# Expert choices in halves, tile one-hots on GpSimd and ScalarE, and a split combine at the end of a two-layer kernel

**Profiler page.** How to read it: one execution, slowest core, us unless ns; L and a number is a source line. 1 busy time by engine, 2 the same in 40 slices (tenths; PEclk the granted TensorE clock), 3 DMA queues, 4 the chain that set the end, 5 groups by cost and what they waited for, 6 DMA issues and landing times.

```text
span 552.5 us, 9828 instructions
## 1 busy us (share of the span) xinstructions
PE 511.5 (93%) x2951; PEld 393.0 (71%) x2951; DVE 358.2 (65%) x1042; ACT 312.7 (57%) x737; POOL 295.2 (53%) x225
## 2 busy tenths in 40 slices
PE   7998999989899999999999999999977989899981
PEld 6556778879678788788788888888755445465561
DVE  6698835728568366566486383433576979997643
ACT  1224266777786676775776765756422358475520
POOL 1002366787678467475676676743130065888860
PEclk9799999999999999999999999999999899999996
DMA  7981457997999767488586697762675022756677
GB/s 241 356 286 41 138 131 162 225 247 191 322 224 274 191 151 175 109 188 182 120 187 147 141 212 153 178 131 30 171 236 183 1 66 58 102 90 99 89 87 229
DMA packets 87395, 90.41 MB, mean 164 GB/s; under 512 B 26768, under 2 KB 75344, under 8 KB 86960
## 3 DMA queue, kind: packets, MB, share of 16 engines
q1 hardware_dynamic: 66720, 61.50, 38.4%
q0 software_dynamic: 19584, 27.24, 28.4%
q10 hardware_dynamic: 1040, 1.05, 0.6%
HBM read 65.32 MB, written 22.60 MB: 159 GB/s over the span
## 4 chain that ended last, share of the span: by engine, by line
PE 63%; DVE 9%; issue 9%; DMA 8%; ACT 6%; POOL 5%; SPq 0%; POOLq 0%; ACTq 0%; DVEq 0%
PE bank L971 12%; PE bank L567 9%; PE bank L980 6%; PE bank L979 6%; DMA expert_sums<-expert_weights,token_of_slot 4%; PE bank L559 4%; PE bank L524 4%; PE bank L492 3%; PE bank L961 3%; POOL tiles L1173 3%; PE bank L576 3%; POOL expert_sums L1180 2%; PE bank L512 2%; PE bank L542 2%; ACT normed L641 2%
## 5 line engine op out<-in xcount | busy, mean ns | idle before, releaser
L941 POOL DMA_INDIRECT expert_sums<-expert_weights,token_of_slot x79 | 128.2, 1623 | 57.3 <-ACT expert_weights L1003 30.6
L933 POOL DMA_INDIRECT expert_weights<-normed_x,token_of_slot x79 | 87.7, 1110 | 110.3 <-DVE token_of_slot L373 49.0
L971 PE MATMUL bank<-expert_weights 128*88 128x128 f32 x632 | 82.6, 273 | 0.4 <-ACT expert_weights L996 0.4
L971 PEld LDWEIGHTS bank<-expert_weights 128*88 128x88 f32 x632 | 72.8, 156 | 1.6 <-issue 1.3
L567 PE MATMUL bank<-out_weights,expert_weights 128*128 128x256 f32 x256 | 59.9, 380 | 2.6 <-DVE residual L830 1.8
L1180 POOL DMA_INDIRECT expert_sums<-expert_weights,token_of_slot x23 | 46.4, 2019 | 13.7 <-issue 5.6
L567 PEld LDWEIGHTS bank<-out_weights,expert_weights 128*128 128x128 f32 x256 | 46.5, 190 | 9.4 <-issue 2.6
L787 DVE SCALAR_TENSOR_TENSOR expert_weights<-bank,blocks_valid 128x64 f32<-128x64 f32 x32 | 7.2, 224 | 63.1 <-ACT expert_weights L655 63.1
L979 PE MATMUL bank<-expert_weights 88*128 88x256 f32 x158 | 47.1, 379 | 0.0
L980 PE MATMUL bank<-expert_weights 89*128 89x256 f32 x158 | 47.1, 379 | 0.0
L1003 ACT ACTIVATE expert_weights<-bank,chosen_bf 128x256 f32<-128x256 f32 x79 | 37.7, 477 | 16.4 <-PE bank L980 16.0
(11 more groups left out here) (283 smaller groups left out, 1071.0 us busy)
## 6 DMA issues: line engine op xcount, KB each, us to landing
expert_weights<-experts_out SPq DMA_DIRECT2D x79, 192.8 KB, 3.5
expert_weights<-experts_in SPq DMA_DIRECT2D x79, 176.0 KB, 3.7
expert_weights<-L_ffn_wi SPq DMA_DIRECT2D x32, 128.0 KB
expert_weights<-w_comp SPq DMA_DIRECT2D x1, 2048.0 KB, 12.1
expert_weights<-fold_g SPq DMA_DIRECT2D x1, 2048.0 KB, 14.5
expert_sums<-zeros SPq DMA_DIRECT2D x2, 1024.0 KB, 13.5
expert_weights<-L_ffn_wo SPq DMA_DIRECT2D x16, 128.0 KB
normed<-expert_sums SPq DMA_DIRECT2D x2, 1024.0 KB, 6.7
```

The source lines that it names most:

```text
L933: nc.gpsimd.indirect_dma_start(xt0[g % 4], None, xn0, bass.IndirectOffsetOnAxis(ap=MAP[:, g:g + 1], axis=0)).then_inc(gathered[g % 4], 16)
L941: nc.gpsimd.indirect_dma_start(sums0[g % 2], bass.IndirectOffsetOnAxis(ap=MAP[:, g:g + 1], axis=0), yt0[g % 4], None, compute_op=ALU.add). ...
L971: ins = nc.tensor.matmul(ps[5][0:DHB, c * P:(c + 1) * P], w[:, k * DH + c * DHB:k * DH + (c + 1) * DHB], xT0[g % NXT][:, k * P:(k + 1) * P ...
```

**Starting point.**

- time, median of 3 runs: 557.43 us (556.4 to 557.67)
- profiled execution, its own time: 554.29 us
- its span: 552.5 us
- busy: PE, DVE, ACT, POOL: 511.5, 358.2, 312.7, 295.2 us
- chain that ended last, by engine: PE 63%, DVE 9%, issue 9%, DMA 8%, ACT 6%, POOL 5%
- granted TensorE clock, mean: 0.983 of full speed

**Reference program.**

```python
xn = _layernorm(x)
x = x + _L0_attn_ref(xn, ...) + _L0_ffn_ref(xn, ...)
xn = _layernorm(x)
x = x + _L1_attn_ref(xn, ...) + _L1_ffn_ref(xn, ...)
...
# _L0_ffn_ref: 2 shared experts, 32 routed ones, the best 6 for each token
logits = flat @ router_w + router_b
topk_p, topk_i = jax.lax.top_k(jax.nn.softmax(logits), 6)
topk_p = topk_p / jnp.sum(topk_p, axis=-1, keepdims=True)
...
# _L0_attn_ref: 16 heads, window of 64, and keys of blocks of 16 tokens
ck = rmsnorm(h.reshape(b, nb, 16 * 256) @ W_comp, k_norm_w)
...
# _L1_ffn_ref: 8 experts, the best 2 for each token, silu(x @ wi_0) * (x @ wi_1) @ wo
# _L1_attn_ref: q and k turned by rope, normed, features sin and cos of q @ R.T, heads meet within a token, then Wo
```

**Modification.** In the first layer the logits of tiles 0 to 3 and 4 to 7 go to two banks, each with its own signal; the first shared matmul group stands between them, and the choices (`choose_dve`) are made for each half. The running sum over tiles leaves VectorE: `rank_pe` adds each tile's choices to all later ones by a matmul over a broadcast. Of the one-hots in the first layer VectorE makes only `ma`; `mt` is a difference from GpSimd, squared on ScalarE and made a one-hot by Relu(token - token * square). The block keys' matmuls are accumulated in two row groups of a bank, one for each half of the contraction, and VectorE adds the two. In the second layer the first `rope_qk` comes ahead of the last values and logits, and the one-hot of places is made and used in two halves. At the end each of the two loads of the sums is cut in four, and the attention's projection is added ahead of both.

```diff
-        def route_dve(dve, st, E, K, layer):
+        def choose_dve(dve, st, E, K, layer, tiles):
             ONEH, PROD, LOGIT, CUM = route_room(layer)
             lg, tp, ti = v3(LOGIT[:, 0:NT * E], NT), v3(TOP[:, :], NT), v3(TOPI[:, :], NT)
-            tf, g3 = v3(TOPF[:, :], NT), v3(GATE[:, 0:NT * K], NT)
+            tf, lo, hi = v3(TOPF[:, :], NT), tiles[0], tiles[-1] + 1
             oh = ONEH[:, 0:NT * K * E].rearrange("p (t k e) -> p t k e", t=NT, k=K)
-            pr = PROD[:, 0:NT * K * E].rearrange("p (t k e) -> p t k e", t=NT, k=K)
-            for t in range(NT):
+            for t in tiles:
                 st(nc.vector.max(tp[:, t, :], lg[:, t, :]))
             st.wait()
-            for t in range(NT):
+            for t in tiles:
                 st(nc.vector.max_index(ti[:, t, :], tp[:, t, :], lg[:, t, :]))
             st.wait()
-            st.link(nc.vector.tensor_copy(TOPF[:, :], TOPI[:, :]))
-            for t in range(NT):
+            st.link(nc.vector.tensor_copy(tf[:, lo:hi, :], ti[:, lo:hi, :]))
+            for t in tiles:
                 st(nc.vector.tensor_tensor(oh[:, t], bc(IOTA[:, 0:E].unsqueeze(1), [P, K, E]),
                                            bc(tf[:, t, 0:K].unsqueeze(2), [P, K, E]), ALU.is_equal))
             st.wait()
-            st.link(nc.vector.tensor_reduce(v3(CUM[:, 0:NT * E], NT),
-                                            ONEH[:, 0:NT * K * E].rearrange("p (t k e) -> p t e k", t=NT, k=K),
+            st.link(nc.vector.tensor_reduce(v3(CUM[:, 0:NT * E], NT)[:, lo:hi, :],
+                                            ONEH[:, lo * K * E:hi * K * E].rearrange("p (t k e) -> p t e k", t=hi - lo, k=K),
                                             AX, ALU.add))
-            st(nc.vector.tensor_copy(MASKB[:, 0:NT * E], CUM[:, 0:NT * E]))
-
-            st.link(nc.vector.memset(CUMB[:, 0:E], 0.0))
-            for t in range(1, NT):
-                st.link(nc.vector.tensor_tensor(CUM[:, t * E:(t + 1) * E], CUM[:, (t - 1) * E:t * E],
-                                                CUM[:, t * E:(t + 1) * E], ALU.add))
-            nc.vector.tensor_copy(CUMB[:, E:(NT + 1) * E], CUM[:, 0:NT * E]).then_inc(chosen, 1)
+
+        def route_dve(dve, st, E, K, layer):
+            CUM, g3, tp = route_room(layer)[3], v3(GATE[:, 0:NT * K], NT), v3(TOP[:, :], NT)
+            st.link(nc.vector.memset(MASKB[:, NT * E:(NT + 1) * E], 0.0))
+            nc.vector.tensor_copy(MASKB[:, 0:NT * E], CUM[:, 0:NT * E]).then_inc(chosen, 1)
             nc.vector.tensor_tensor(g3, tp[:, :, 0:K], bc(tp[:, :, 0:1], [P, NT, K]), ALU.subtract).then_inc(gates_sub, 1)
...
+            nc.vector.tensor_scalar(MTILE, MTILE, MAGIC, -MAGIC, ALU.add, ALU.add).then_inc(map_t, 1)
+            dve.wait_ge(map_t, 1)
             st.link(nc.vector.scalar_tensor_tensor(out=v3(MPOS, NT), in0=v3(MTILE, NT), scalar=-float(P), in1=slots, op0=ALU.mult, op1=ALU.add))
         def map_dve(dve, t):
             k = slice(t * K0, (t + 1) * K0)
             if t >= 2:
-                dve.wait_ge(map_c, t - 1)
                 dve.wait_ge(map_ps, t - 1)
-            nc.vector.tensor_tensor(v3(mt[t % 2], K0), bc(IOTA[:, 0:NT0].unsqueeze(1), [P, K0, NT0]),
-                                    bc(MTILE[:, k].unsqueeze(2), [P, K0, NT0]), ALU.is_equal).then_inc(map_b, 1)
             nc.vector.tensor_tensor(v3(ma[t % 2], K0), bc(IOTA[:, :].unsqueeze(1), [P, K0, P]),
                                     bc(MPOS[:, k].unsqueeze(2), [P, K0, P]), ALU.is_equal).then_inc(map_a, 1)
+        def map_pool(pool, t):
+            if t >= 2:
+                pool.wait_ge(map_c, t - 1)
+            nc.gpsimd.tensor_tensor(v3(mt[t % 2], K0), bc(IOTA[:, 0:NT0].unsqueeze(1), [P, K0, NT0]),
+                                    bc(MTILE[:, t * K0:(t + 1) * K0].unsqueeze(2), [P, K0, NT0]), ALU.subtract).then_inc(map_b, 1)
+
         def map_act(act, t):
+
             act.wait_ge(map_b, t + 1)
+            nc.scalar.activation(mt[t % 2], mt[t % 2], ACT.Square).then_inc(map_q, 1)
+            act.wait_ge(map_q, t + 1)
             if t >= 2:
                 act.wait_ge(map_ps, t - 1)
-            nc.scalar.activation(mb[t % 2], mt[t % 2], ACT.Copy, scale=TOK[:, t:t + 1]).then_inc(map_c, 1)
+            nc.scalar.activation(mb[t % 2], mt[t % 2], ACT.Relu, scale=TOK[:, NT + 1 + t:NT + 2 + t], bias=TOK[:, t:t + 1]).then_inc(map_c, 1)
         def map_pe(pe, t):
             pe.wait_ge(map_a, t + 1)
...
         def rank_pe(pe, E, bank, layer):
             pe.wait_ge(chosen, layer + 1)
+            nc.tensor.matmul(bank[:, 0:(NT + 1) * E], BEFOREB[:, :], MASKB[:, 0:(NT + 1) * E], start=True, stop=False)
             for t in range(NT):
-                nc.tensor.matmul(bank[:, t * E:(t + 1) * E], BEFOREB[:, :], MASKB[:, t * E:(t + 1) * E],
-                                 start=True, stop=False)
-                nc.tensor.matmul(bank[:, t * E:(t + 1) * E], ONESB[:, :], CUMB[:, t * E:(t + 1) * E],
-                                 start=False, stop=True)
-            nc.tensor.matmul(bank[:, NT * E:(NT + 1) * E], ONESB[:, :], CUMB[:, NT * E:(NT + 1) * E],
-                             start=True, stop=True).then_inc(rank_ok, 1)
+                later = bank[:, (t + 1) * E:(NT + 1) * E].rearrange("p (n e) -> p n e", e=E)
+                ins = nc.tensor.matmul(later, ONESB[:, :], bc(MASKB[:, t * E:(t + 1) * E].unsqueeze(1), [P, NT - t, E]),
+                                       start=False, stop=(t == NT - 1))
+            ins.then_inc(rank_ok, 1)
         def layernorm_stats(dve, st, tiles):
...
-            nc.vector.tensor_tensor(v3(MA1, NSL), bc(IOTA[:, :].unsqueeze(1), [P, NSL, P]),
-                                    bc(MPOS1.unsqueeze(2), [P, NSL, P]), ALU.is_equal).then_inc(map_a, 1)
+            n = NSL // 2
+            for i in range(2):
+                nc.vector.tensor_tensor(v3(MA1, NSL)[:, i * n:(i + 1) * n, :], bc(IOTA[:, :].unsqueeze(1), [P, n, P]),
+                                        bc(MPOS1[:, i * n:(i + 1) * n].unsqueeze(2), [P, n, P]), ALU.is_equal).then_inc(map_a, 1)
         def map1_experts(dve, st):
...
         def map1_pe(pe):
-            pe.wait_ge(map_a, NT + 1)
             for j in range(NSL):
+                if j % (NSL // 2) == 0:
+                    pe.wait_ge(map_a, NT + 1 + j // (NSL // 2))
...
             layernorm_dve(dve, st, 3, TILES1[2])
             take_values(dve, st, 1)
+            rope_qk(dve, 0, 0)
             take_values(dve, st, 2)
             st.wait()
+            choose_dve(dve, st, E1, K1, 1, range(NT))
             route_dve(dve, st, E1, K1, 1)
-            for c in range(NQK):
+            for c in range(1, NQK):
                 rope_qk(dve, 0, c)
             route_dve_slots(dve, st, E1, K1, ps[2], 1)
             map1_dve(dve, st)
...
                         turns(dve, st, part + 1)
             assert 3 * NT >= NT1
-            for b in range(B - 1):
+            for b in range(B):
                 take_project1(dve, b)
-            dve.wait_ge(ao_rd, B - 1)
+            dve.wait_ge(ao_rd, B)
             for i in range(2):
                 r = (NT0 + NT1 + i) % 2
-                dve.wait_ge(sum1_ld[r], 16)
-                if i == 0:
-                    st.link(nc.vector.tensor_tensor(X[:, :], X[:, :], SUMS1[r], ALU.add))
-                else:
-                    for b in range(B):
-                        x, y = (z[:, b * TPB * HID:(b + 1) * TPB * HID] for z in (X[:, :], SUMS1[r]))
-                        ins = nc.vector.tensor_tensor(x, x, y, ALU.add)
-                        ins.then_inc(f_ok, 1)
-            dve.wait_ge(f_ok, B)
-            take_project1(dve, B - 1)
+                for b in range(B):
+                    dve.wait_ge(sum1_ld[r][b], 16)
+                    if i:
+                        dve.wait_ge(part_ok, b + 1)
+                    x, y = (z[:, b * TPB * HID:(b + 1) * TPB * HID] for z in (X[:, :], SUMS1[r]))
+                    nc.vector.tensor_tensor(x, x, y, ALU.add).then_inc(f_ok if i else part_ok, 1)
         with nc.Block() as block:
...
                     sp.wait_ge(added[r], in_ring(NT0 + NT1, 2, r))
-                    sp.dma_start(v3(SUMS1[r], NT), sums1[r][0:T, :].rearrange("(t p) d -> p t d", p=P)).then_inc(sum1_ld[r], 16)
+                    for b in range(B):
+                        sp.dma_start(v3(SUMS1[r], NT)[:, b * TPB:(b + 1) * TPB, :],
+                                     sums1[r][b * S:(b + 1) * S, :].rearrange("(j p) d -> p j d", p=P)).then_inc(sum1_ld[r][b], 16)
                 rows = out.rearrange("b (j p) d -> b p j d", p=P)
                 for b in range(B):
                     sp.wait_ge(f_ok, b + 1)
-                    if b == B - 1:
-                        sp.wait_ge(ao_rd, B)
                     sp.dma_start(rows[b], x3[:, b * TPB:(b + 1) * TPB, :]).then_inc(f_st, 16)
                 sp.wait_ge(f_st, 16 * B)
...
+                pool.wait_ge(ld_c, N_C)
+                pool.wait_ge(map_t, 1)
```

(59 more changed lines are left out.)

**Forecast.** The prediction took the chain of waits as the bound, VectorE limiting first-layer routing and TensorE later stages. Gains of 2.4, 2.1, 1.2 and 2.6 us sum to 8.3 us, giving 549.5 us, range 545.5 to 553.5.

**Outcome.** Change in run time: -1.5%.

| | before | after |
|---|---|---|
| time, median | 556.91 us (555.64 to 557.67) | 547.1 us (546.78 to 551.15) |
| ratio | | 0.985, 95% interval 0.9813 to 0.9887 |
| profiled execution, its span | 552.5 us | 545.0 us |
| granted TensorE clock, mean | 0.983 | 0.991 |
| busy PE, DVE, ACT, POOL, us | 511.5, 358.2, 312.7, 295.2 | 504.8, 356.5, 316.8, 308.2 |

What follows compares the result with a forecast made beforehand.

Steps and rivals of the forecast that it cites:

- the routing and map of the first layer: First layer, first logits to the map: choices in halves and no running sum were counted to gain 2.4 us of 4.3.
- Slots known 4.3 us sooner: First-layer routing: first-half choices fill VectorE's 4.22 us idle time and the 1.55 us running sum leaves, slots 4.3 us sooner.
- One-hot stage "about 13 us, as before": First-layer one-hots: VectorE gives up 0.65 us a tile, ScalarE runs two 0.69 us passes; eight tiles still take about 13 us.
- the danger: First-layer map: GpSimd's difference far over 1.4 us a tile, say 3, map some 10 us later, 559 us; slower 0.07.
- Block keys, two row groups that overlap, 2.1 us: Block-key matmuls: alternating row groups overlap, saving about 3.6 us of 7.27; VectorE's key norm then limits, leaving 2.1 us.
- Second layer, 1.2 us: Second layer: no running sum, an earlier first rope and matmuls no longer waiting for it gain 1.2 us.
- End, adds and stores as quarters land, 2.6 us: Kernel end: adds and stores start as quarters of the 7.20 us load land, not after all of it; 2.6 us.
- Later stages should just shift: Later stages: limited by TensorE, so they should just shift, with no gain or loss of their own.

**Why the prediction held, and which steps of it did not.**

The forecast was 549.5 us (545.5 to 553.5), the measured time 547.1 us, 9.8 us below the kernel before. The direction was right, and each stage that was to become shorter did. That the sum came so close is in part luck: for the routing and map of the first layer, the block keys, the second layer up to its first gather and the end the forecast had 2.4, 2.1, 1.2 and 2.6 us, together 8.3 us; the two traces show 2.4, 2.0, 2.5 and 2.8 us, together 9.7 us, of which 2.2 us were lost in stages that were to just shift. Their spans differ by 7.5 us.

- **Main cause: the first layer's choices in halves.** With VectorE made to wait for the logits of both halves, and nothing else undone, the kernel took 553.03 us, 5.9 us more than the change. The forecast had the mechanism (choices of the first half fill 4.22 us in which VectorE stood idle), but put all of the routing at 2.4 us. It missed TensorE. When the choices came 2.57 us later, TensorE idled 2.48 us, its granted clock over the next stretch was 0.69 instead of 1.00, and the last map matmuls came 4.2 us later. Filling the gap with matmuls of zeros brought the stretch from the counting to the last shared group ahead of the map from 10.03 to 8.56 us, so 1.5 of the 4.2 us are the clock. A time for that alone was not shown (554.01 us with the zeros, which themselves held the counting up by 1.7 us). Of what the 5.9 us hold beyond the 4.2, the trace puts 1.4 us down to a low clock in the second layer, which is not shown to hang on the choices.
- **Slots known 4.3 us sooner: 5.05 us.** The counting started at 24.05 instead of 29.10 us. VectorE took up the first logits 4.24 us sooner (14.47 instead of 18.71 us) and needed 0.81 us less from there to the counting: the running sum of 1.55 us is gone, but the second round of small instructions gives part of it back. The clock is not in this: the shared matmul group between the halves kept TensorE at 1.00 instead of 0.50 during the second half's logits, but even at 0.50 these were done at 18.67 us before the change, and VectorE is busy with the first half until 18.98 us.
- **One-hot stage "about 13 us, as before": longer.** From the counting to the last map matmuls it was 20.86 us before and 23.52 us after, 2.7 us more. 0.9 us are a later first map (2.75 us behind the start of the one-hots, before 1.82), behind two passes of ScalarE (0.59 and 0.78 us) for one; the forecast had 1.9 us for that. 1.7 us are the tiles themselves: from the first map matmuls to the last it took 10.98 us before and 12.71 us after, where the forecast had no change. GpSimd's difference took 1.35 us in the mean, under the 1.4 us beyond which it was called the danger; but VectorE's own one-hot went from 0.95 to 1.43 us beside it. The Trainium skill, GPSIMD Engine Reference, section 8 (Key points), says that GpSimd shares its SBUF interfaces with VectorE, with contention for VectorE instructions that have two SBUF inputs, as this one has; the trace agrees, 952 ns alone and 1426 ns in the mean beside GpSimd. About 1.0 of the 1.7 us goes with TensorE's clock, which fell to 0.52 behind 1.94 us of idleness: with the zeros it stayed at 1.00 there and the tiles took 11.70 us. The 2.4 us that the forecast left of the routing gain were measured as 2.39 us, but by two errors that cancel: an earlier start and a longer stage.
- **The move of the one-hots is no gain.** With both one-hots on VectorE again the last map matmuls came 2.1 us sooner (45.47 instead of 47.57 us), and the kernel took 547.4 us, the same as with the move. In its trace the lead shrank to 0.9 us at the key transposes, because the key norm waited 1.24 us for a small GpSimd operation, and was lost in the second layer, where the query matmuls ran at a lower clock than in the change's trace (1.4 us). So taking 0.65 us a tile off VectorE was not the gain; whether it costs about 1 us where the clock is the same was not shown.
- **Block keys, two row groups that overlap, 2.1 us: confirmed.** In two row groups 64 matmuls took 4.05 instead of 7.34 us, and the key norm on VectorE became the limit behind them (a wait of 1.18 us), as forecast. With one row group again the transposes came 2.0 us later against the map and the kernel took 550.09 us. The Trainium skill, TensorE: Matmul & The Clock Gate, Part 3 (Packing small matmuls), says that matmuls whose outputs start at different PSUM partitions use different columns of the array and run side by side; the trace agrees, with 1.8 times the speed for two groups of 64.
- **Second layer, 1.2 us: the size depends on the clock, and one reason was wrong.** The stage became 2.5 us shorter (from the second loaded sum to the first gather 43.49 us before, 40.98 us after). The early rope is no part of it: with the rope behind the choices again, the stage took 40.72 us. In three runs with this stage unchanged (one-hots of the first layer on VectorE; late choices, without and with the zeros) it took 42.4 us, since the eight query matmuls behind the counting ran in 5.4 us, at granted clocks of 0.58 to 0.77, as before the change. In the change and in the other three (rope put back, loads whole, block keys in one row group) they ran in 3.7 us at 1.00, and the stage took 40.7 to 41.0 us. So about 1.1 us are left for what the change did here, the running sum that left VectorE and the one-hot of places in two halves, which no run takes apart. The 1.4 us between the two kinds of run are the clock's; the same program showed both, so that the change's trace had the faster one is luck.
- **End, adds and stores as quarters land, 2.6 us: confirmed.** From the last scatter to the end it took 16.71 us before and 13.88 us after; with the loads whole and the old order again 16.85 us, and the kernel took 549.42 us. But a new wait came in: all additions stand behind the last projection. In the run with the rope put back, the heads' last load took 6.49 us, the additions started only at 538.9 us and the end took 16.8 us again.
- **"Later stages should just shift": not quite.** Of the 4.35 us at the transposes of the keys 2.70 us were left at the second layer. 0.56 us went up to the first query matmul of the attention, where TensorE now waited 0.45 us for VectorE's copies of the keys. Another 1.09 us lie in the attention and its expert tiles, where seven traces of the change and its variants, with the same program there, ranged from 326.3 to 327.65 us (before 326.1, after 327.2), and 0.54 us in the expert tiles of the second layer (91.5 us before, 92.0 after, 90.7 to 92.3 in the variants), so no cause can be read off either.

**What to carry to other kernels.**

An engine's idle time ahead of a serial chain is the place for the first half of the chain's work, and it pays twice if TensorE waits behind it and its clock would fall (2.57 us of delay and 1.5 us of clock here): look for the clock behind every idle time of TensorE, not only for the idle time. When work is moved to another engine, price the engine it leaves as well: VectorE's compare, with two tensors read from SBUF, took half as long again beside GpSimd here. And where several small parts make one change, follow the start of the same instructions through both traces, stage by stage; a term that fits in the sum may be two errors that cancel.

**What was unexpected of the hardware.**

- A VectorE compare of 128x768 elements took 950 to 954 ns alone and 1127 to 1729 ns where a 128x474 subtraction on GpSimd overlapped it. The subtraction took 0.97 to 0.98 us where it had started first, though the compare ran beside the rest of it, and up to 1.69 us where the compare had.
- A ten-matmul filler of 128x256 zeros took 4.48 us, recorded as 20 matmuls, not the half of it that I had taken from the length of a recorded one.
- An idle time of 2.2 us ahead of the second layer's counting and the same eight query matmuls left the clock at 1.00 in some runs and was followed by a mean of 0.58 to 0.76 over parts of these matmuls in others (3.7 and 5.4 us), with no difference in the program there. Likewise 1.94 us of idleness ahead of the map matmuls came before a clock of 0.52 in the change, and before 1.00 in the run with the zeros.
